# A graph network's edge loops: the order in which VectorE walks a one-hot comparison and a cross product

### What does this kernel compute?

```python
ss, vv = (s[src], v[src])
e0 = sh[:, 0:1]
e1 = sh[:, 1:4]
dot = jnp.einsum('eui,ei->eu', vv, e1)
out0 = C0 * (ss * e0 @ W1 + dot * INV3 @ W2)
p3 = (ss @ W3)[:, :, None] * e1[:, None, :] * INV3
p4 = jnp.einsum('eui,uw->ewi', vv * e0[:, :, None], W4) * INV3
p5 = jnp.einsum('eui,uw->ewi', jnp.cross(vv, e1[:, None, :]), W5) * INV6
out1 = C1 * (p3 + p4 + p5)
m = jnp.concatenate([out0, out1.reshape(-1, 3 * MUL1)], axis=1)
m_agg = jax.ops.segment_sum(m, dst, num_segments=n)
```

### What does the change do?

The comparison and the three subtractions of the cross product get the same operands, elements and outputs, in another order: the chunk index (q or j, 4 values) is the innermost one that the instruction walks, and the 128 columns, or the 32 features, are outside it. The buffers stay laid out as they were. Neighbours in the walk are now 512 bytes apart in `hot`, 384 bytes in `prod` and, with 384 floats to a chunk, 1536 bytes in `msg`; `rel` is read in contiguous groups of four, and each ramp value four times over. The instructions, waits and signals are the same in number and place.

```diff
@@ -1064,8 +1064,9 @@
                 if has(j, u, -2):
                     dve.wait_ge(agg_done, i - 1)
                 dve.wait_ge(rel_ready, i + 1)
-                dve.tensor_tensor(hot[:, m, :, :], net.ramp[:, :].unsqueeze(1).broadcast_to([P, JB, P]),
-                                  rel[:, m, :].unsqueeze(2).broadcast_to([P, JB, P]), ALU.is_equal)\
+                dve.tensor_tensor(hot[:, m, :, :].rearrange("p q n -> p n q"),
+                                  net.ramp[:, :].unsqueeze(2).broadcast_to([P, P, JB]),
+                                  rel[:, m, :].unsqueeze(1).broadcast_to([P, P, JB]), ALU.is_equal)\
                     .then_inc(hot_ready, 1)
                 dve.wait_ge(gathered[u], 64 * j + 64)
                 r = rows[:, u, :, :]
@@ -1099,7 +1100,9 @@
                     dve.tensor_tensor(out[:, :, S0:VD], p(0, 0), p(1, 1), ALU.add).then_inc(prod_ready, 1)
                     for k in range(3):
                         a, b = (k + 1) % 3, (k + 2) % 3
-                        dve.tensor_tensor(o3[:, :, k, 2 * V0:3 * V0], p(a, b), p(b, a), ALU.subtract)
+                        dve.tensor_tensor(o3[:, :, k, 2 * V0:3 * V0].rearrange("p j f -> p f j"),
+                                          p(a, b).rearrange("p j f -> p f j"), p(b, a).rearrange("p j f -> p f j"),
+                                          ALU.subtract)
                     dve.wait_ge(prod_ready, 2 * i + 2)
                     dve.tensor_tensor(out[:, :, S0:VD], out[:, :, S0:VD], p(2, 2), ALU.add).then_inc(dve_msgs, 1)
                 else:
```

### Where does the old version spend its time?

How to read it: one execution, slowest core, us unless ns; L and a number is a source line. 1 busy time by engine, 2 the same in 40 slices (tenths; PEclk the granted TensorE clock), 3 DMA queues, 4 the chain that set the end, 5 groups by cost and what they waited for, 6 DMA issues and landing times. The chain is left out here.

```text
span 7159.9 us, 112613 instructions
## 1 busy us (share of the span) xinstructions
PE 5158.2 (72%) x24940; PEld 3052.9 (43%) x24941; DVE 5269.3 (74%) x11149; ACT 1924.6 (27%) x6590; POOL 3571.2 (50%) x3482
## 2 busy tenths in 40 slices
PE   5267677577688878888877777777688856666666
PEld 4133333266444445555545555555344423333324
DVE  9677777655599989999964555555599978887874
ACT  2122222200011123333333223222111134444443
POOL 0177777600000047777751777777100067777772
PEclk9998998899999989999985998999899978888886
DMA  2344555477523223333351333333532222232333
GB/s 74 90 139 138 138 136 137 121 204 203 155 94 99 100 61 87 87 87 87 88 67 53 76 77 76 77 77 74 79 111 101 100 62 77 77 78 75 79 74 61
DMA packets 687274, 693.46 MB, mean 97 GB/s; under 512 B 350501, under 2 KB 597011, under 8 KB 687023
## 3 DMA queue, kind: packets, MB, share of 16 engines
q0 software_dynamic: 166656, 344.94, 18.8%
q1 hardware_dynamic: 427094, 286.00, 14.4%
q10 hardware_dynamic: 93414, 61.10, 3.8%
HBM read 555.46 MB, written 113.95 MB: 93 GB/s over the span
## 5 line engine op out<-in xcount | busy, mean ns | idle before, releaser
L964 POOL DMA_INDIRECT e_rows<-table,e_far x2640 | 2731.9, 1035 | 2900.8 <-ACT e_far L975 2101.9
L1195 PE MATMUL e_agg_ps<-e_msg,e_hot 128*128 128x385 f32 (+1 forms) x3520 | 1435.5, 558 | 573.1 <-DVE e_msg L1104 444.4
L1195 PEld LDWEIGHTS e_agg_ps<-e_msg,e_hot 128*128 128x128 f32 x3520 | 720.3, 215 | 1193.7 <-issue 902.4
L747 POOL DMA_INDIRECT made<-sp_made,sp_place x832 | 837.8, 1007 | 560.3 <-DVE sp_made L718 348.0
L610 PE MATMUL sp_row_ps<-tab,sp_hotT 128*128 x1664 | 770.2, 615 | 353.0 <-DVE sp_hotT L690 352.1
L1189 PE MATMUL e_agg_ps<-e_msg,e_hot 128*128 128x288 f32 x1760 | 665.1, 463 | 190.7 <-DVE e_msg L1084 173.0
L610 PEld LDWEIGHTS sp_row_ps<-tab,sp_hotT 128*128 128x128 f32 x1664 | 339.5, 214 | 783.0 <-issue 782.6
L1641 DVE TENSOR_TENSOR n_even<-n_xrep,n_arep 128x2048 f32<-128x2048 f32 x260 | 593.8, 2284 | 58.5 <-DMA n_xrep<-n_flat 58.5
L1641 DVE TENSOR_TENSOR n_odd<-n_xrep,n_arep 128x3072 f32<-128x3072 f32 (+1 forms) x260 | 538.9, 2073 | 81.8 <-PE n_us_ps L1374 81.4
L1089 DVE TENSOR_TENSOR e_prod<-e_rows,e_recs 128x384 f32<-128x384 f32 x660 | 402.1, 665 | 204.0 <-DMA e_rows<-table,e_far 201.4
L1184 PE MATMUL e_agg_ps<-e_rows,e_hot 128*128 128x160 f32 x1760 | 438.2, 334 | 145.6 <-DMA e_rows<-table,e_far 129.0
(11 more groups left out here) (320 smaller groups left out, 7812.4 us busy)
## 6 DMA issues: line engine op xcount, KB each, us to landing
e_recs<-made SPq DMA_DIRECT2D x220, 400.0 KB
n_xrep<-n_flat SPq DMA_DIRECT2D x520, 128.0 KB
sp_keyb<-dst_row ACTq DMA_DIRECT2D x416, 128.0 KB
e_rows<-table,e_far POOLq DMA_INDIRECT x2640
n_arep<-n_flat SPq DMA_DIRECT2D x260, 128.0 KB
e_recs<-rec_dst SPq DMA_DIRECT2D x440, 46.0 KB
made<-sp_made,sp_place POOLq DMA_INDIRECT x832
sp_recs<-rec_dst SPq DMA_DIRECT2D x416, 23.0 KB
```

Source lines behind the costliest of these rows:

```text
L747: pool.indirect_dma_start(made, bass.IndirectOffsetOnAxis(ap=place[:, u, q:q + 1], axis=0), to[:, u % SO, q, :], None).then_inc(stored[u % ...
L964: pool.indirect_dma_start(rows[:, u, q, :], None, table[0:NT * P, :], bass.IndirectOffsetOnAxis(ap=far[:, u, q:q + 1], axis=0))\
L1195: last = pe.matmul(agg_ps[m][:, 0:C], hot[:, m, q, :], msg[:, m, q, 0:C], start=(q == 0), stop=(q == JB - 1))
```

### How long did it take before?

| what | value |
|---|---|
| median of 3 (lowest to highest) | 7170.4 us (7167.3 to 7180.37) |
| the profiled execution's time | 7161.74 us |
| its span | 7159.9 us |
| VectorE busy | 5269.3 us (74%) |
| TensorE matmul busy | 5158.2 us (72%) |
| GpSimd busy | 3571.2 us (50%) |
| ScalarE busy | 1924.6 us (27%) |
| granted TensorE clock, mean | 0.897 |

### What did the forecast say?

VectorE was taken to share the lead with the row gathers; half its growth in the first and third loops gave 43 to 156 us, leaning to +125 us: 7295 us, range 7180 to 7410.

### Did it help?

Run time went up by 1.4%.

| what | before | after |
|---|---|---|
| median | 7174.23 us (7167.3 to 7180.37, 4 runs) | 7277.71 us (7269.8 to 7288.24, 4 runs) |
| ratio after / before | | 1.0145, 95% interval 1.0127 to 1.0163 |
| span of the profiled execution | 7159.9 us | 7268.0 us |

A forecast was written before the change was run, and what follows sets the result against it.

The forecast's parts named there:

- VectorE shares the lead with the row gathers: Three edge loops: VectorE nearly always busy per step in the first and third, its idle time ending with gathered rows.
- the rows arrive no earlier: Edge loops: gathered rows come no earlier and waits come in bursts, so only half of VectorE's growth was let through.
- VectorE is busy 4.5 us of 5.1 a step: First edge loop: 998 us over 220 steps; the third: 971 us over 220, 4.4 us of 5.5.
- the comparison grows by 0.14 to 0.52 us: One-hot comparison, 512 elements written 512 bytes apart: 0.28 to 1.0 ns more per element on its 687 ns.
- a subtraction by 0.04 to 0.13 us: Third loop's three subtractions, 128 elements each, 287 ns before: 0.28 to 1.0 ns more per element.
- a 12-byte stride: Lower bound for wide strides: a product reading every third float takes 665 against 558 ns, 0.28 ns per element.
- one more pass over the elements: Upper bound for wide strides, an estimate: 1.0 ns per element, as 128 more elements cost 129 ns.
- the second loop hides its part in 535 us of waiting: Second edge loop: 32 to 113 us more VectorE work, hidden in 535 us of waiting for rows.
- half of the growth reaches the end: First loop's 32 to 113 us and third's 55 to 199 us of VectorE work: half lengthens the kernel, 43 to 156 us.
- the subtractions add to it: Third loop: each of three subtractions grows by 0.04 to 0.13 us, within that loop's 55 to 199 us of added work.
- the way to the other side: Strided writes are buffered and free, the subtractions' 24 us vanish in gather waits, time stays 7172 us; within 0.2% given 16%.

### Why the prediction came out near, and where it was wrong

The kernel was forecast at 7295 us, within 7180 to 7410, and slower at 80%; it took 7277.71 us. The sum was nearly right, the way to it was not. The forecast let half of VectorE's growth in the first and third loops reach the end; with the measured 77 and 141 us that half is 109 us, and the span grew by 108 us. That is luck: the loops grew by 12.0, 33.3 and 63.3 us, the second one by nearly a third of the whole where the forecast had nothing.

The main cause of the slowdown: the row gathers that GpSimd issues one behind the other pace all three edge loops, and a gather that starts while VectorE runs an operation with two operands in SBUF takes longer. The one-hot comparison is such an operation. In the new order it takes 1.04 us in place of 0.69 us, so it holds up a gather under it for longer: one in the second loop took 1.32 us before and another 1.61 us after, against 0.95 us undisturbed. In the second loop this is the whole growth (62.2 us of hold under the comparison before, 94.0 us after). In the third the comparison's own hold grew by 17.8 us and that of the products, additions and subtractions behind it by 49.4 us, since the gathers now fall under them otherwise; how was not taken apart. The 2640 gathers take 107.9 us more, and the profiled span grew by 108.1 us (7159.9 to 7268.0 us). With the comparison alone in the new order the kernel took 1.0133 of the time before, with the whole change 1.0145. With the comparison just as slow, but its ramp read from PSUM in the second and third loops, the kernel took 7061.97 us, 0.9863 of the time before.

- Forecast: VectorE shares the lead with the row gathers, and the rows arrive no earlier. It named the gathers beside VectorE, but this is the step that failed: the change's effect on the gathers was put at nothing. The gathers alone pace the loops and took 107.9 us more. The traces show VectorE waiting for rows, and the rows wait for GpSimd, whose gaps between gathers are 0.30 us each before and after. GpSimd is busy for about three quarters of the loops, and nearly all of the rest are these gaps.
- Forecast: VectorE is busy 4.5 us of 5.1 a step in the first loop and 4.4 of 5.5 in the third. Both windows were divided by 220 steps but hold 863 and 836 gathers, so 216 and 209 steps: 4.6 us of 5.2 and 4.6 us of 5.8. The sum does not use these.
- Forecast: the comparison grows by 0.14 to 0.52 us and a subtraction by 0.04 to 0.13 us. They grew by 0.352 and 0.096 us, inside the bounds. The bounds came from a 12-byte stride and from one more pass over the elements.
- Forecast: the second loop hides its part in 535 us of waiting. It grew by 33.3 us. VectorE's time is hidden there indeed: 417 ns of VectorE work a step with an operand in PSUM, added to the kernel before, left this loop at 1180.9 us, unchanged. What is not hidden is the hold on the gathers.
- Forecast: half of the growth reaches the end, 43 to 156 us, with a lean to +125 us. Over all three loops VectorE's work grew by 294 us and the span by 108 us, 37%; but no share of VectorE's work is what counts. About as much added VectorE work a step (0.32 us by its busy total, against 0.33 us for the comparison's new order) in the second and third loops cost 0.21% (interval 0.06 to 0.36%) when it held nothing up.
- Forecast: the subtractions add to it, by up to 86 us of work in the third loop (3 x 0.13 us x 220). With them alone in the new order the kernel was faster, 0.9946 of the time before (0.9927 to 0.9964), though they took 386 ns each; the gathers of the third loop took 12.0 us less. On top of the comparison's new order they took those gathers 13.1 us further up. Why the sign turns is open.
- Forecast as the way to the other side: strided writes cost nothing and the time stays. The comparison, whose wide strides are in its write only, speaks against the first half: it took 1.04 us in place of 0.69. That the subtractions' added work vanishes in the waits did come true when they were changed alone.

The Trainium skill (SBUF — State Buffer, section "Door 1: The DMA port swizzle", the note on cachelines) has a penalty for each access that crosses into a new 16-byte line; the trace agrees, with 0.69 ns more per element for neighbours 512 bytes apart.

The Trainium skill (SBUF — State Buffer, section "Who interferes with whom") says that a VectorE instruction with two SBUF inputs contends with a GpSimd instruction that reads SBUF, and one with at most one SBUF input, outside the 2-port modes, does not. This kernel's traces agree: of 282 gathers well under the comparison before, 278 took over 1.0 us, and of 158 under an addition that has an operand in PSUM, none. The same section infers that generating descriptors needs only the write side, so that such a VectorE operation would not stall it. Taken alone that would leave these gathers untouched; the 278 held ones decide against it for gathers, which also read their indices (`e_far`) from SBUF. Which part of a gather waits was not taken apart.

### What carries over to other kernels?

When GpSimd issues gathers back to back, ask of each VectorE operation not only how long it runs but whether it has two operands in SBUF: such an operation holds up the gather that starts under it, and its length is then on the gathers' path even where VectorE itself waits half of the time. An operand moved to PSUM takes the hold away, here for 1.4% of the kernel against the one before, even with the slower comparison (the old order with the ramp in PSUM was not run). The busy share of an issuing engine is no measure of its slack; look at the gaps between its instructions and at what ends them. And walk a VectorE operation so that neighbours in the walk are neighbours in memory, in the output too: 128 x 512 elements took 1039 ns in place of 687 ns otherwise.

### What did the runs show of the hardware?

- Which of the two gives way depends on which comes first, within about 0.04 us. In the second loop of the kernel before, the 21 gathers that start from the comparison's start to 0.036 us after it take their usual 0.95 us, and the comparison takes up to 0.76 us in place of 0.68 instead. The 158 that start from 0.038 us on, and not in the comparison's last 0.15 us, are held.
- A held gather goes on before the comparison ends. By the medians held gathers end 0.82 us (before) and 0.70 us (after) behind the comparison, though an undisturbed one takes 0.95 us. If some 0.04 us of a gather pass before the hold, as the bullet above suggests, 0.91 us are left, and the gather goes on about 0.09 us ahead of the comparison's end in the old order and 0.21 us in the new. These two are estimates; that they lie 0.12 us apart does not depend on the 0.04 us. That the hold ends when the operands have been read, with the strided write still going on, would fit; it was not tested by itself.
- The comparison with 512 bytes between neighbours of its write costs 0.69 ns per element more (352 ns for 512). Its reads changed their order too, to contiguous or repeated ones, and the write's share was not measured by itself. The subtraction, with 384 bytes on both reads and 1536 on the write, costs 0.75 ns more (96 ns for 128). A read of every third float costs 0.28 ns more.
- Where the ramp lies made no difference to the comparison's own time: 1039 ns from SBUF and 1039 ns from PSUM.
- In the kernel with the ramp in PSUM the granted TensorE clock of the window around the second loop was 0.97, against 0.90 before and 0.89 after, with the same matmuls in a shorter loop. TensorE does not pace the loop, and nothing was done to explain it.
